# A tile store whose pieces start at multiples of 64 and 32 bytes, with a tile stride of 3,136 bytes

## What was changed

The three pieces of a tile lay 258 columns (1,032 bytes) apart, and a tile was 774 columns (3,096 bytes) long. Now they begin at columns 0, 256 and 520, and a tile is 784 columns (3,136 bytes) long. The start of `v_lo` (piece 0) in tile k was at 24k modulo 64 bytes and is at 0; that of `v_hi` (piece 2) was at 16 + 24k and is at 32; that of `zb1` (piece 1) was at 8 + 24k and is at 0. The column of ones behind `zb1` now lies in the gap ahead of piece 2, and `zab`, the output for both halves of z, has no gap between them. The buffer is 320 bytes longer per partition, and what is allocated behind it moves by that much. Instructions, their sizes and their order are the same.

```diff
-        PIECE = F + 2
+        AT = (0, F, 2 * F + 8)
+        TILE = 3 * F + 16
         tiles_at = nc.sbuf_base
-        tiles_sb = sb("tiles_sb", [P, NT, 3 * PIECE], F32R)
-        plain_sb = shared("plain_sb", [P, NT, 3 * PIECE], F32, tiles_at)
-        pieces = [[tiles_sb[:, :, h * PIECE + f * P:h * PIECE + (f + 1) * P] for f in range(FT)] for h in range(3)]
-        cT = [tiles_sb[:, :, h * PIECE:h * PIECE + F] for h in range(3)]
+        tiles_sb = sb("tiles_sb", [P, NT, TILE], F32R)
+        plain_sb = shared("plain_sb", [P, NT, TILE], F32, tiles_at)
+        pieces = [[tiles_sb[:, :, at + f * P:at + (f + 1) * P] for f in range(FT)] for at in AT]
+        cT = [tiles_sb[:, :, at:at + F] for at in AT]
         v_lo = tiles_sb[:, :, 0:F]
-        v_hi = tiles_sb[:, :, 2 * PIECE:2 * PIECE + F]
-        v_hi1 = tiles_sb[:, :, 2 * PIECE:2 * PIECE + F + 2]
-        v_ones = tiles_sb[:, :, 2 * PIECE + F:2 * PIECE + F + 2]
-        zab = plain_sb[:, :, 0:2 * PIECE].rearrange("p i (h s) -> p i h s", h=2)
+        v_hi = tiles_sb[:, :, AT[2]:AT[2] + F]
+        v_hi1 = tiles_sb[:, :, AT[2]:AT[2] + F + 2]
+        v_ones = tiles_sb[:, :, AT[2] + F:AT[2] + F + 2]
+        zab = plain_sb[:, :, 0:2 * F].rearrange("p i (h s) -> p i h s", h=2)
         za = plain_sb[:, :, 0:F]
-        zb1 = plain_sb[:, :, PIECE:PIECE + F + 1]
-        z_ones = plain_sb[:, :, PIECE + F:PIECE + F + 1]
+        zb1 = plain_sb[:, :, AT[1]:AT[1] + F + 1]
+        z_ones = plain_sb[:, :, AT[1] + F:AT[1] + F + 1]
```

## What the kernel has to compute

```python
h = relu(layernorm(x))                              # x: [8, 1024, 256], adj: [8, 1024, 1024]
agg = einsum('bij,bjf->bif', adj, h) / max(sum(adj, -1), 1e-6)
x = x + relu(concat([h, agg], 2) @ W.T)             # first layer, W: [256, 512]
h = relu(layernorm(x))
def conv(x, W, b):                                  # hypergraph convolution
    H = (adj != 0)
    w = adj[:, 0, :]                                # the first row, as weights
    D = inverse_or_0(einsum('nce,ne->nc', H, w)); B = inverse_or_0(H.sum(1))
    m = B * (H^T @ (x @ W.T))
    return D * (H @ m) + b
t = layer_norm(relu(conv(h, W1, b1)), gamma, beta)  # W1: [512, 256]
x = x + conv(t, W2, b2) + h                         # W2: [256, 512]
```

## The kernel as it stood

| what | value |
|---|---|
| time, median of 3 runs (lowest to highest) | 1033.58 us (1032.06 to 1034.04) |
| time of the profiled execution | 1031.1 us |
| its span in the trace | 1029.1 us |
| PE (TensorE matmul) busy | 1014.3 us, 99% |
| PEld (weight load) busy | 914.8 us, 89% |
| DVE (VectorE) busy | 801.7 us, 78% |
| ACT (ScalarE) busy | 416.8 us, 41% |
| POOL (GpSimd) busy | 464.9 us, 45% |
| granted TensorE clock in all 40 slices | 9 tenths or more |
| chain of waits that ended last | PE 92%, DVE 4%, issue 2% |

### One profiled run, no edit

One profiled execution on the slowest core, in us unless ns is written; L12 is line 12 of the kernel. 1 busy time (PEld: TensorE's weight loads), 2 busy tenths in 40 slices (PEclk: granted clock), 3 DMA queues, 4 the chain that ended last, 5 costly groups with the idle time before them and its releaser, 6 DMA issues.

```text
span 1029.1 us, 20042 instructions
## 1 busy us (share of the span) xinstructions
PE 1014.3 (99%) x6416; PEld 914.8 (89%) x6416; DVE 801.7 (78%) x1673; ACT 416.8 (41%) x995; POOL 464.9 (45%) x956
## 2 busy tenths in 40 slices
PE   7999999999999999999999999999999999999998
PEld 3897988989989899898988999898998989989898
DVE  6879678786987869878698787887878777788773
ACT  2255332363324543255422554235532365323351
POOL 5685533644245442545506455063551735417150
PEclk9999999999999999999999999999999999999999
DMA  9630052500544014520145201461014700241001
GB/s 347 224 123 21 12 174 99 189 22 18 167 134 151 20 41 143 186 99 20 41 143 217 86 2 41 146 240 63 0 53 151 260 25 0 90 135 42 1 1 42
DMA packets 44884, 102.15 MB, mean 99 GB/s; under 512 B 5552, under 2 KB 22192, under 8 KB 44848
## 3 DMA queue, kind: packets, MB, share of 16 engines
q1 hardware_dynamic: 44848, 101.70, 28.8%
HBM read 93.26 MB, written 8.42 MB: 99 GB/s over the span
## 4 chain that ended last, share of the span: by engine, by line
PE 92%; DVE 4%; issue 2%; ACT 1%; POOL 1%; DMA 0%; DVEq 0%; ACTq 0%; SPq 0%
PE acc L596 22%; PE acc L455 16%; PE acc L456 16%; PE acc L541 5%; PE acc L560 5%; PE acc L523 5%; PE acc L521 5%; PE acc L508 5%; PE acc L564 3%; PE acc L536 3%; PE tp L550 3%; PE acc L503 2%; PE acc L493 2%; DVE d_scrap L987 1%; DVE y_sb L1088 0%
## 5 line engine op out<-in xcount | busy, mean ns | idle before, releaser
L455 PE MATMUL acc<-tiles_sb,H 128*128 128x256 f32 (+1 forms) x1024 | 250.1, 285 | 2.8 <-DVE tiles_sb L1190 1.7
L456 PE MATMUL acc<-tiles_sb,H 128*128 128x256 f32 x1024 | 246.6, 281 | 0.0
L596 PE MATMUL acc<-plain_sb,adjT_in 128*128 128x257 f32 x1024 | 223.2, 379 | 0.0
L596 PEld LDWEIGHTS acc<-plain_sb,adjT_in 128*128 128x128 f32 x1024 | 193.1, 189 | 29.3 <-issue 0.5
L455 PEld LDWEIGHTS acc<-tiles_sb,H 128*128 128x128 f32 x1024 | 193.2, 189 | 8.1 <-DVE tiles_sb L1190 3.3
L456 PEld LDWEIGHTS acc<-tiles_sb,H 128*128 128x128 f32 x1024 | 193.1, 189 | 1.5
L836 POOL TENSOR_TENSOR neg_mean<-zero,x_mv 128x1 f32<-128x1 f32 x64 | 19.2, 300 | 237.1 <-DVE x_mv L1136 237.1
L755 ACT ACTIVATE h_sb<-s_sb,nmr,rstd 128x256 f32<-128x256 f32 x64 | 38.4, 600 | 197.8 <-POOL nmr L860 197.8
L455 PE MATMUL acc<-g_sb,HT 128*128 128x256 f32 x512 | 117.9, 278 | 0.3
L456 PE MATMUL acc<-g_sb,HT 128*128 128x256 f32 x512 | 117.1, 277 | 0.0
L523 PE MATMUL acc<-HT,g_sb 128*128 128x512 f32 x256 | 100.4, 392 | 0.0
(11 more groups left out here) (113 smaller groups left out, 2030.5 us busy)
## 6 DMA issues: line engine op xcount, KB each, us to landing
adj_in<-in_adj SPq DMA_DIRECT2D x64, 512.0 KB, 5.8
adjT_in<-in_adj_t SPq DMA_DIRECT2D x64, 512.0 KB, 3.6
x_sb<-in_x SPq DMA_DIRECT2D x32, 256.0 KB, 4.5
out<-s_sb SPq DMA_DIRECT2D x64, 128.0 KB, 3.9
cT_raw<-in_x_t SPq DMA_DIRECT2D x28, 256.0 KB, 3.9
wrow<-in_adj SPq DMA_DIRECT2D x8, 512.0 KB, 5.7
mean_row<-means SPq DMA_DIRECT2D x7, 512.0 KB, 3.6
w_raw<-in_w SPq DMA_DIRECT2D x3, 512.0 KB, 5.0
```

The costliest lines, as they stand in the source:

```text
L455: nc.tensor.matmul(acc(key, t)[:, 0:wide], lhs, hi, start=opens, stop=False)
L456: last = nc.tensor.matmul(acc(key, t)[:, 0:F], lhs, lo, start=False, stop=closes)
L596: last = nc.tensor.matmul(acc("A", i)[:, 0:F + 1], adjT_in[:, i % SLOTS, k, :], zb1[:, k, :], start=(k == 0), stop=(k == NT - 1))
```

## Measured

Slower: a run takes 0.58% more time than it did.

The changed kernel takes 1039.36 us (median of 6 runs, 1036.12 to 1040.64), beside 1032.53 us of the kernel before (also 6 runs): 1.0058 times as long, 95% interval 1.0041 to 1.0075. It became slower, where a gain of 9.6 us was forecast. Its profiled execution took 1037.38 us with a span of 1035.4 us, 6.3 us longer than the span before.

A forecast was written before the change was run, and what follows sets the result against it. TensorE was taken to bound the kernel, paced by its moving operand: 4.6 ns off each of 2048 matmuls in C1 and C3 gives 9.5 us; 9.6 us was taken off, predicting 1024.0 us, within 1020.5 to 1029.5.

The forecast's parts named there:

- a piece starting at a multiple of 32 bytes is read as fast as g_sb: Moving operands in C1 and C3: a start at 32 is as good as 64; any other costs about 6 ns a matmul.
- the gain of all pieces at 9.5 us: C1 and C3, 2 x 1024 matmuls: from 119.0 to 114.4 ns each, 4.6 ns x 2048 = 9.5 us.
- what lies behind the store: Buffers after the tile store: the prediction named no effect of moving them and gave no size.
- g_sb's pace in C4 as its model: Matmuls reading g_sb's gapless pieces: 228.7 ns a pair, 114.4 ns each, the pace expected for the store's pieces.
- 12.1 ns a pair: Store's pieces against g_sb's: 240.8 against 228.7 ns a pair; over 1024 pairs 12.4 us, an upper bound.
- TensorE does bound the stages that changed: C1 and C3: TensorE bounds them, the chain of waits is 92% PE, and matmuls follow without gaps.
- its waits in C3 for the pieces that other engines write: TensorE's waits in C3 on y's pieces: only 2.7 us in all; perhaps a tenth of a microsecond a graph lost.
- The way to the other side: End of the stages: VectorE and the next graph's load set it, PE merely waits longer, 1033 us; no separate chance given.

## Looking back

### Why the prediction was wrong

**The main cause of the measured outcome.** The changed kernel is 6.8 us slower in the main because its tile store is 320 bytes longer. That pushes g_sb, the moving operand of the stage C4 (the product H times g, where H is the mask of `adj`), from 64 to 0 modulo 128 bytes, level with HT, the stationary operand (the mask transposed), which starts at 0. With both level, the matmuls of C4 run 120.0 ns apart (1,024 of them); before, most ran 113.3 ns apart. That is 6.0 of the 6.3 us by which the profiled span grew. It was shown from both sides. With the old store and 64 unused bytes ahead of g_sb, which makes it level with HT, the kernel took 1037.7 us and C4 was again at 120.0 ns in every graph. With the new store and 192 unused bytes ahead of g_sb, which sets it 64 apart from HT again, it took 1031.6 us, 0.9987 of the kernel before (0.9975 to 1.0000). With g_sb at the same distance from HT modulo 256, the old and the new store also take the same time in a second pair: 1036.5 us with the old store and 128 unused bytes ahead of g_sb, 1036.6 us with the new store and 64. So the new layout itself costs nothing that shows in these two pairs, and gives next to nothing. With g_sb level, the new store took 1.7 us more than the old; the intervals against the kernel before, 1.0041 to 1.0075 and 1.0032 to 1.0055, overlap, and what this rest is stays open.

**The step that failed first: that a piece starting at a multiple of 32 bytes is read as fast as g_sb.** The stages C1 and C3 (H transposed times h, and times y) read the store's pieces as their moving operands; in C3 each step has one tile of it. The prediction took two steps of C3, one at 117.3 and one at 120.7 ns, the faster with one of its two pieces at a multiple of 32. It read from them that such a piece runs at g_sb's 114.4 ns and any other at about 6 ns more, and put the gain of all pieces at 9.5 us. (Its own sum, 4.6 ns x 2048, is 9.4 us, and it then took 9.6 off; nothing hangs on that.) With every piece at a multiple of 32, the same two steps run at 118.0 and 117.9 ns, C1 takes 123.6 us as before, and C3 gains 0.6 us. Over all graphs the steps of the odd tiles, which had no such piece, went from 119.9 to 118.3 ns; those of the even tiles, which had one and got the second, went from 117.4 to 117.6. So a second piece at a multiple of 32 was worth nothing: the even steps were not half way to g_sb's pace. The two steps also differed in something else: in even tiles both pieces already began at multiples of 16, in odd tiles 8 bytes off. Which of the two made the odd steps slower is not separated.

What g_sb had and the pieces had not was therefore not the multiple of 32. Both of g_sb's pieces lay 64 bytes apart from the stationary operand, modulo 128, in every matmul of a stretch. Even that is not enough for C1 and C3: with both pieces of every tile 64 apart from H, their stationary operand, C1 took 124.1 and C3 126.7 us, and only two of eight C3 steps came to 114 ns. Why the others did not is open: modulo 256 these two, tiles 5 and 7, lay 192 bytes from H, but so did tiles 1 and 3.

**The step that was left out: what lies behind the store.** The prediction took g_sb's pace in C4 as its model and put what the change does to C4 itself at nothing, without a reason. The diff moves g_sb: whatever is allocated behind a buffer that grows moves with it. The price of the move, 11.7 ns on each of 512 pairs of matmuls (6.0 us), was nearly the whole difference between the store's pieces and g_sb's (12.1 ns a pair), of which the prediction meant to win a part elsewhere.

**The step that held.** TensorE does bound the stages that changed, and no wait took the time: its waits in C3 for the pieces that other engines write went from 2.7 to 2.8 us, and C4's 6.0 us appear in full in the span. The way to the other side that the prediction named, VectorE or the load of the next graph setting the end, did not happen; C1 and A (the product with `adj`) are unchanged to 0.1 us.

**What is shown and what is not.** Shown is that the place of one operand against the other matters, not the address of g_sb alone. With HT moved by 64 bytes and g_sb left at 0 modulo 128, C4 left 120.0 ns: six graphs were at 113.3, two at 117.8. Over eight kernels, the changed one, the one before and six in which buffers were moved, the 16 stretches of C4 with distance 0 modulo 128 are all at 120.0 ns, and the 48 with distance 64 are at 113.3 (23 of them) or 117.8 (25), none at 120. The stage W2, whose operands hn and w2_sb lie on either side of the store, points the same way: with these two level modulo 128 it takes 97.7 to 98.4 us (three kernels), and 96.9 to 97.5 with 64 bytes between them (five). Two cases were not tried: both operands at 64 modulo 128, and a distance of 128 modulo 256, as the level kernels are all level modulo 256 too. So "distance modulo 128" is the simplest rule that fits, not the only one.

Which of 113.3 and 117.8 ns a stretch gets is not settled. It is fixed within the first matmuls and then lasts for the stretch, and it fell either way with the old store (7 of 8 fast; with g_sb moved by 128 bytes, 1 of 8) and with the new one (2 and 6 of 8). The distance modulo 256 leans on it: at 192 bytes 13 of 16 stretches are fast, at 64 bytes 10 of 32, six of these ten in the kernel with HT moved. So moving g_sb by 128 bytes, which keeps the distance modulo 128 but not modulo 256, still cost 3.5 us; in the trace of that kernel C4 is 3.3 and C2 (H times g, transposed) 1.4 us longer than before. That the two reads of TensorE disturb each other is the likely mechanism, not a proven one: the load of the next stationary operand runs beside the stream of the moving one (loads are busy for 89% of the span, matmuls for 99%), and in C4 it takes 192 ns at 120.0 ns a matmul and 188 or 189 ns otherwise.

The Trainium skill, page "TensorE: Matmul & The Clock Gate", section "Step-by-step: what each phase is for", says that TensorE has two independent read ports, one for the streaming operand and one for the load of the stationary operand. The runs here do not show the two as independent in time: moving either operand by 64 bytes changed the pace from 120.0 to 113.3 or 117.8 ns. Whether the ports are the cause was not tested. The Trainium skill, page "SBUF — State Buffer", section "Specifications (TRN2)", names 16-byte cache lines, with a penalty for each crossing to a new line. The trace here does not show that as the limit of C1: all its starts became multiples of 16, and its 123.6 us did not move. The steps of C3 with odd tiles, whose starts were 8 bytes off, did gain 1.6 ns a matmul, which would agree, but their starts changed modulo 32 and 64 at the same time.

### What to carry to other kernels

When a buffer changes its size, list what is allocated behind it and look at the matmuls that read those, too; pad the buffer so that they keep their places, or test the pad alone, before judging the change. To find what a difference between two groups of matmuls comes from, look at all the rows that should follow the rule (here all eight steps, not two), and vary the one property in the kernel instead of reading it from two rows: an unused column block ahead of one buffer does it in one line. Differences of 0.4% between layouts came here from the pace at which long stretches of matmuls settled (1032.9 and 1036.5 us with the same store and g_sb 128 bytes further on), so measure a gain by placement again in each program.

### What the runs showed of the hardware that was not expected

A long run of equal matmuls (128x256, one load of the stationary operand each) settled in C4 at one of three paces and stayed there. At a granted clock of 1.0, the level of 2.4 GHz, these were 113.3, 117.8 and 120.0 ns after the first 16 matmuls or fewer, and the same loop body on the same addresses had 113.3 in one graph and 117.8 in the next.

C2, where g_sb is the stationary and HT the moving operand (512 columns), goes by the distance modulo 256 alone in these eight kernels. In every graph the first 48 matmuls are 227.1 ns apart with the two level, 229.0 to 229.3 at 192 bytes and 233.2 to 233.4 at 64; the stage takes 118.9 and 119.1, 119.6 and 119.7, and 121.0 to 121.3 us. So C2 is fastest where C4 is slowest.
